# A feed-forward input turned by a transposing DMA instead of TensorE and ScalarE

**Profile.** How to read it: one execution, slowest core, us unless ns; L and a number is a source line. 1 busy time by engine, 2 the same in 40 slices (tenths; PEclk the granted TensorE clock), 3 DMA queues, 4 the chain that set the end, 5 groups by cost and what they waited for, 6 DMA issues and landing times.

```text
span 1043.5 us, 25213 instructions
## 1 busy us (share of the span) xinstructions
PE 999.3 (96%) x9679; PEld 670.7 (64%) x9679; DVE 886.6 (85%) x2066; ACT 562.1 (54%) x852; POOL 670.7 (64%) x786
## 2 busy tenths in 40 slices
PE   7888999999999999999999999999999999999875
PEld 6745666666666666666666666666666666656633
DVE  5988887778888988898888988898888988888795
ACT  3644445455555556555565555555565555655344
POOL 3145554557767777777767777777777766665655
PEclk9999999999999999999999999999999999999989
DMA  9334343333334433333434333433423333222201
GB/s 355 135 81 111 53 65 64 64 65 54 70 68 74 74 75 62 77 74 65 76 63 75 73 74 67 71 79 59 79 64 74 59 63 58 43 52 57 46 1 36
DMA packets 221942, 77.19 MB, mean 74 GB/s; under 512 B 202928, under 2 KB 218880, under 8 KB 221312
## 3 DMA queue, kind: packets, MB, share of 16 engines
q1 hardware_dynamic: 221664, 75.54, 35.2%
q10 hardware_dynamic: 160, 0.04, 0.0%
HBM read 22.06 MB, written 4.19 MB: 25 GB/s over the span
## 4 chain that ended last, share of the span: by engine, by line
PE 81%; DVE 7%; POOL 3%; issue 2%; ACT 1%; DMA 0%; POOLq 0%; DVEq 0%; SPq 0%
PE bank L966 29%; PE bank L1017 14%; PE bank L1052 14%; PE bank L1003 8%; PE bank L1035 7%; PE bank L1076 2%; PE bank L1138 2%; PE bank L1148 2%; PE bank L1119 0%; DVE gram_row L2123 0%; POOL scores L1603 0%; DVE a_l L2005 0%; PE bank L1223 0%; DVE q_l L1960 0%; DVE k_l L1988 0%
## 5 line engine op out<-in xcount | busy, mean ns | idle before, releaser
L1367 ACT ACTIVATE q_h<-bank,vecs 128x512 f16<-128x512 f32 x128 | 87.9, 687 | 199.4 <-PE bank L966 199.3
L2005 DVE SCALAR_TENSOR_TENSOR a_l<-bank,vecs,a_h 128x512 f16<-128x512 f32 x124 | 92.8, 749 | 73.5 <-ACT a_h L1401 73.5
L1052 PE MATMUL bank<-wo_h,a_h 128*128 128x256 f16 x480 | 130.8, 273 | 1.3 <-issue 1.1
L1052 PE MATMUL bank<-wo_l,a_h 128*128 128x256 f16 x480 | 130.8, 273 | 0.0
L1052 PE MATMUL bank<-wo_h,a_l 128*128 128x256 f16 x480 | 130.8, 273 | 0.0
L1603 POOL TENSOR_TENSOR scores<-scores,row_max 128x512 f32<-128x512 f32 x63 | 65.7, 1042 | 93.3 <-DVE row_max L1982 93.3
L1614 POOL TENSOR_TENSOR scores<-scores,row_inv 128x512 f32<-128x512 f32 x63 | 65.6, 1042 | 70.7 <-DVE row_inv L2011 70.5
L1389 ACT ACTIVATE k_h<-bank,vecs 128x512 f16<-128x512 f32 x128 | 87.5, 683 | 37.7 <-PE bank L966 37.5
L1988 DVE SCALAR_TENSOR_TENSOR k_l<-bank,vecs,k_h 128x512 f16<-128x512 f32 x128 | 95.4, 745 | 13.4 <-ACT k_h L1389 13.1
L1035 PE MATMUL bank<-p_T,v_h 128*128 128x128 f16 x1024 | 99.3, 219 | 5.3 <-issue 5.3
L1003 PE MATMUL bank<-k_h,q_h 128*128 128x64 f16 x1024 | 103.1, 193 | 0.5 <-issue 0.4
(11 more groups left out here) (380 smaller groups left out, 3178.5 us busy)
## 6 DMA issues: line engine op xcount, KB each, us to landing
x_ring<-in_x_dram SPq DMA_DIRECT2D x32, 128.0 KB, 2.5
inputs<-in_ctx_dram SPq DMA_DIRECT2D x30, 128.0 KB, 2.2
out_dram<-y_out SPq DMA_DIRECT2D x27, 128.0 KB, 1.7
raw_k<-in_L_xattn_ki_w_dram SPq DMA_DIRECT2D x4, 512.0 KB, 5.5
raw_q<-in_L_xattn_q_w_dram SPq DMA_DIRECT2D x4, 512.0 KB, 10.4
raw_v<-in_L_xattn_vi_w_dram SPq DMA_DIRECT2D x1, 2048.0 KB, 17.9
factors<-f_block SPq DMA_DIRECT2D x112, 16.0 KB, 1.8
x_ring<-in_L_xattn_nq_s_dram SPq DMA_DIRECT2D x1, 1024.0 KB, 10.0
```

Of the source, the lines that this page charges most:

```text
L1052: mm = pe.matmul(bank_o[:, 0:DIM], a[:, quad % 2, h, s * P:(s + 1) * P], w[:, head * DIM:(head + 1) * DIM], start=h == 0 and i == 0, stop= ...
L1367: act.activation(q_h[:, j % 2, :, half], product_bank(j, "q")[:].rearrange("p (b t) -> p b t", t=SEQ), ACT.Identity, bias=vecs[:, j:j + 1] ...
L2005: dve.scalar_tensor_tensor(a_l[:, (u - 1) % 2, s, :], product_bank(j, "a")[:], value_bias(j), a_h[:, (u - 1) % 2, s, :], ALU.add, ALU.subt ...
```

**Timings so far.**

- time, median of 3 runs: 1045.81 us (1044.24 to 1047.77)
- the profiled execution: 1045.36 us, span 1043.5 us
- TensorE matmul busy: 999.3 us (96%)
- VectorE busy: 886.6 us (85%)
- ScalarE busy: 562.1 us (54%)
- GpSimd busy: 670.7 us (64%)
- DMA queue q1: 35.2% of 16 engines' span
- mean granted TensorE clock: 0.993 of full speed

**Reference program.**

```python
x = x + cross_attention(layernorm(x), ctx_2048, ...)
h = layernorm(x)
residual = bf16_round(h)
h = mx_layernorm(h, ln_w, ln_b)
h = mx_linear(h, W1, b1)      # mx_quant(h) @ mx_quant(W1).T + b1, rounded to bf16
h = mx_gelu(h)
h = mx_linear(h, W2, b2)
x = x + bf16_round(residual + h)
```

**Modification.** The turn of `h_q` for the blocks inside the turns is one transposing DMA issued by SyncE, at the head of each quad of its `body`. TensorE's `ff_turn_in` and ScalarE's copy into `h_T` in the turns are gone, and `ff_up` waits for the DMA's semaphore and, for its first half, for what `ff_turn_in` had waited for to have `bank_ff` free. The last such block (`late_b`), after the turns, is turned by TensorE as before, with its semaphore renamed.

```diff
+                def turn_h(b):
+                    if b.exists(n_blocks):
+                        need(sp, fq_done, b, n_blocks)
+                        need(sp, fl1_mm, b + -1, n_blocks, 2)
+                        sp.dma_start_transpose(h_T[:].rearrange("p (c t) -> p c t", t=P), h_q[:]).then_inc(h_turned, 16)
+
...
                 def body(turn):
                     for u in range(BLOCKS):
+                        turn_h(block_of(turn, u, -6)[0])
                         if turn.first > 0 or u > 1:
                             spread_factors(*block_of(turn, u, 3))
                         turn_inputs(*block_of(turn, u, 4))
...
-                def ff_turn_in(b):
-                    if b.exists(n_blocks):
-                        need(pe, fq_done, b, n_blocks)
-
-                        need(pe, up_done, b + -1, n_blocks, 2)
-                        need(pe, out_step, b + -2, n_blocks, OUT_STEPS, 1)
-                        dst = bank_ff[:].bitcast(BF16)
-                        for c in range(KC):
-                            mm = pe.transpose(dst[:, c * P:(c + 1) * P], h_q[:, c * P:(c + 1) * P], ident_b[:])
-                        mm.then_inc(ft1_mm, 1)
-
                 def ff_up(b, half):
                     if b.exists(n_blocks):
-                        need(pe, hT_done, b, n_blocks)
+                        need(pe, h_turned, b, n_blocks, 16)
                         if half == 1:
                             need(pe, up_done, b, n_blocks, 2, 1)
+                        else:
+                            need(pe, up_done, b + -1, n_blocks, 2)
+                            need(pe, out_step, b + -2, n_blocks, OUT_STEPS, 1)
...
-                        if s == 0:
-                            ff_turn_in(fresh + -1)
                         head_values(n + -4, at_tile(turn, 8, j // 2 - 2), at_tile(turn, HEADS, QUAD * u - 1),
...
-                        b = fresh + -1
-                        if s == 0 and b.exists(n_blocks):
-                            need(act, ft1_mm, b, n_blocks)
-                            act.activation(h_T[:], bank_ff[:].bitcast(BF16)[:, 0:DIM], ACT.Identity).then_inc(hT_done, 1)
```

More of the change, by code:

```diff
@@ L636, in main @@
         ph_turned, pl_turned = sem("ph_turned"), sem("pl_turned")
-        g_turned, diag_set = sem("g_turned"), sem("diag_set")
+        g_turned, h_turned, diag_set = sem("g_turned"), sem("h_turned"), sem("diag_set")
         xh_turned, xl_turned = sem("xh_turned"), sem("xl_turned")
@@ L651, in main @@
         fa_step, fa_pow, fa2_step, fa2_pow, fq_step = (sem(n) for n in ("fa_step", "fa_pow", "fa2_step", "fa2_pow", "fq_step"))
-        ft1_mm, fl1_mm, ft2_mm, fl2_mm = (sem(n) for n in ("ft1_mm", "fl1_mm", "ft2_mm", "fl2_mm"))
+        fl1_mm, ft2_mm, fl2_mm = (sem(n) for n in ("fl1_mm", "ft2_mm", "fl2_mm"))
         hT_done, up_done, gelu_done, gT_done = (sem(n) for n in ("hT_done", "up_done", "gelu_done", "gT_done"))
@@ L1285, in late_turn_in @@
                         mm = pe.transpose(bank_ff[:].bitcast(BF16)[:, c * P:(c + 1) * P], h_q[:, c * P:(c + 1) * P], ident_b[:])
-                    mm.then_inc(ft1_mm, 1)
+                    mm.then_inc(d_tin, 1)
                 def late_up(half):
-                    need(pe, hT_done, late_b, n_blocks)
+                    pe.wait_ge(hT_done, 1)
                     if half == 1:
@@ L1420, in d_hT_out @@
                     lo, hi = GROUPS[g]
-                    act.wait_ge(d_tin, g + 1)
+                    act.wait_ge(d_tin, g + 1 + (g > 0))
                     first = max(lo - 1, 0) * DIM
@@ L1447, in ff_hT @@
                 def ff_hT(b):
-                    need(act, ft1_mm, b, n_blocks)
+                    act.wait_ge(d_tin, 2)
                     act.activation(h_T[:], bank_ff[:].bitcast(BF16)[:, 0:DIM], ACT.Identity).then_inc(hT_done, 1)
```

**Estimate beforehand.** TensorE was taken to bound the middle of the run. A 0.2 us wait a block for h_T, against 0.11 us of transposes saved, left 0.09 us net, 2.3 us over 26 blocks: 1048 us predicted, range 1042.5 to 1055 us.

**Outcome.** Run time stayed within half a per cent, up by 0.34%.

| | before | after |
|---|---|---|
| time, median of 18 runs each | 1046.96 us | 1050.2 us |
| lowest to highest | 1043.78 to 1049.11 us | 1046.98 to 1056.3 us |
| ratio, 95% interval | | 1.0034 [1.0022, 1.0046] |
| the profiled execution | 1045.36 us, span 1043.5 us | 1049.04 us, span 1047.2 us |

A forecast was written before the change was run, and what follows sets the result against it.

The forecast's parts named there:

- the sum: Over 26 blocks at the up projection: a 0.2 us wait, 0.09 us net of the removed transposes, 2.3 us in all.
- TensorE alone sets the pace in the middle: Middle of the run: TensorE is busy throughout, so work taken from it and waits given to it count in full.
- Two transposes hold TensorE for 0.11 us a block: The two transposes of h_q leaving TensorE: 0.11 us a block, 2.9 us over 26 blocks, under 0.3% of the time.
- ScalarE's copy: The copy into h_T leaves ScalarE, busy little more than half the time: worth nothing by itself.
- The DMA stands behind SyncE's wait for the store: SyncE's in-order queue: store of an older block's result issued at 510.06, taking 0.35 us; turn of h_q at about 510.45.
- It lands 2.4 to 2.5 us after its issue: The transposing DMA of h_q: estimated landing after 2.4 to 2.5 us, so h_T is there at 512.85 to 512.95.
- TensorE stands still for 0.2 us, 0.09 net, 2.3 us in all: At the up projection, waiting for h_T: 0.2 us a block, 0.09 us after the transposes saved, 2.3 us over 26 blocks.
- The SyncE work behind has more slack than 1.2 us: SyncE work behind the new DMA moves by 1.2 us; its readers, Gram block and value products, have more slack.
- The strongest other way: At the up projection: the transpose lands in 2.2 us or less, no wait is left, 1042.9 us; no separate chance given.
- The likeliest case: Whole kernel: 1048 us, with a net loss of 0.09 us a block, 2.3 us over 26 blocks.

**Why the prediction was right, and where it was off.**

The main cause of the measured slowdown is that TensorE, the engine that sets the pace, waits at the up projection for h_T. With the DMA that makes h_T issued ahead of the store of y_out instead of behind it, and nothing else changed, the kernel took 1046.07 us instead of 1050.2 (before: 1046.87), and the wait in ordinary blocks was gone. With neither the transposes nor a wait for the DMA it took 1045.03 us, so the waits of the changed kernel are worth about 5 us.

The prediction had this mechanism, the sign, and a range that holds the time; but the range, 1042.5 to 1055 us, holds the time before as well. It gave a change within 0.3% a chance of 0.51 and one slower by over 0.3% a chance of 0.37; the measured 0.34% [0.22, 0.46] falls into the second, with an interval that reaches into the first. That the sum came within about 1 us of the measured change is in part luck: one term was too large and another was missing, as the points show.

- TensorE alone sets the pace in the middle: right. It had no idle time there before, and with the DMA issued some 2.5 us later still, behind four other DMAs, the kernel took 74 us more than the changed one.
- Two transposes hold TensorE for 0.11 us a block: right. In a kernel without them and without the DMA (all but the first block used old inputs) the stores came 0.11 us a block earlier, and the time was 1045.03 us, 1.8 us under before; ScalarE's copy, gone as well, added nothing to that, as forecast. By the Trainium skill ("TensorE: Matmul & The Clock Gate", section "Back-to-back issue gap") a warm matmul, taken by itself, is followed by the next one after its columns divided by 2.4 GHz and 2.5 ns more, 56 ns for 128 columns. The trace agrees, two of them in 0.11 us.
- The DMA stands behind SyncE's wait for the store and goes out 0.39 us after it (510.45 against 510.06 us): right, 0.45 us after it in the trace of the changed kernel.
- It lands 2.4 to 2.5 us after its issue: right for the median, 2.4 us. The Trainium skill ("DMA: Bandwidth & Descriptors", section "Anatomy of one DMA — SWDGE (gpsimd) path") describes, for another issuing path, a part of about 2.0 us that does not shrink with size; the traces fit that, as a transpose of twice the bytes lands after 2.5 us and those of four times the bytes after 2.7 (g_T) and 3.2 us (the probabilities), all medians.
- TensorE stands still for 0.2 us, 0.09 net, 2.3 us in all: too large for the ordinary block, where the wait is 0.16 and the net loss 0.05 us, 0.87 us in twenty blocks. The sum came out near the mark through a term that it lacked: the landing times scatter. One median was put in for all 26 DMAs, but two in the middle landed after 3.1 us, and the two blocks took 0.76 and 0.48 us longer than before. The trace of the kernel before had shown that transposing DMAs with medians of 2.5 and 2.7 us can take 4.5 and 4.4.
- The SyncE work behind has more slack than 1.2 us: right in all blocks but one. There the DMA of odd_l, issued 1.3 us later behind the store than before, took 4.6 us to land, TensorE stopped in front of its reader, the Gram block, and the block took 0.39 us longer. That the stop was for odd_l is inferred from the time. The kernel before with the same DMA added, into a tile that nobody reads, took 1047.12 us, ratio to before 1.0006 [0.9991, 1.0022], and lost nothing in fourteen blocks in a row, so this is a rare cost and not the rule.
- The strongest other way, a landing so early that no wait is left and 1042.9 us: the DMA issued ahead of the store made that happen for ordinary blocks, and yet the kernel took 1046.07 us. TensorE waited 2.8 us for three landings of 4.0 to 4.2 us in the profiled execution. This price too was missing from the sum.

The likeliest case was put at 1048 us, 2.2 us over the time before, and the medians differ by 3.2 us. Of the 3.7 us between the two profiled executions 2.5 are laid out above. 0.84 are there by the first store, from a lag of 1.1 us that stood before the first new DMA was issued, and the remaining 0.3 come after the last ordinary block. Where those two come from was not tested, and how many late landings another execution has is open, as each count is of one profiled execution.

**What to carry to other kernels.**

A DMA in place of work on the engine that sets the pace costs that engine nothing only if it lands before its reader in every block, not in the median one: here 0.11 us of gain a block stood against landings that ranged from 2.3 to 4.2 us. On a queue that is issued in order, the place of the issue is part of the latency: look at what the issuing engine waits for in front of it, and put the transfer ahead of any wait that it doesn't need. And compare the gain first with what a late landing costs: here 0.11 us a block against 0.5 to 1.2 us for each late landing in the middle, and none of the three places that were tried for the DMA made the kernel faster.

**What the runs showed of the hardware.**

- Of otherwise equal transposing DMAs of 64 KB from SBUF to SBUF, most landed after 2.3 or 2.4 us, but three of 26 took 3.1 to 3.9 us in the changed kernel, four of 26 took 4.0 to 4.2 us with the DMA ahead of the store (the last three 87 to 89 us apart), and eight of 26 took 2.9 to 4.1 us where nobody read the tile. With the DMA ahead of the store, the store issued right behind the three late ones was late as well (2.9 to 3.1 us, median 1.9). What holds them up was not found.
- The issue of such a DMA takes SyncE 1.17 us, and that of a four times wider tile 1.23 us, so it hardly grew with the size.
- With the DMA issued 2.5 us later still, TensorE was idle for 2.7 us in nearly every block. Its granted clock fell from 1.00 to 0.50 in two blocks of three, and not in the others, although the wait was the same (2.71 us with the fall, 2.68 us without). It fell after the engine was at work again, and stayed down for about 3.4 us. In the changed kernel, whose longest such wait shows 0.9 us, the granted clock is 1.00 in every stretch of the middle.
